# A two-layer feature-interaction network on one core: block sums taken straight from the PSUM bank, part sums on GpSimd, and first-layer steps at other places

### What is the reference?

```python
e = jnp.stack([tbl_f[ids[:, f]] for f in range(32)], axis=1)   # 512 x 32 x 32
prev = e
for W in (filter_0, filter_1):                                # 1024 x 128, 4096 x 128
    z = jnp.einsum('bhd,bmd->bhmd', e, prev).reshape(b, h * m, d)
    prev = relu(jnp.einsum('bpd,pn->bnd', z, W[0]))
    outs.append(prev)
z = jnp.sum(jnp.concatenate(outs, axis=1), axis=-1)           # 512 x 256
h = jnp.concatenate([z, dense_ctx], axis=1)
h = relu(h @ W_top1 + b_top1)
h = relu(h @ W_top2 + b_top2)
y = h @ W_top3
```

### What does the change do?

- The two chains of a block are joined by one small addition per block. The last step leaves its result in the PSUM bank, and the addition reads it there; it is issued after the first two steps of the next block. The bank is given back only after it. The wide addition per chunk is gone.
- The positive parts of a super are added up by GpSimd in three additions of halving width, at places 17, 23 and 27 of the next super's first chunk; VectorE's reduction is gone.
- Products, roundings, low parts and TensorE's products of the first layer stand at other places, as do the sums of u and the closing product.
- The dense inputs and weights of the tower are rounded in chunk 3, not chunk 1.

```diff
 A_BANKS = 2
 D_BANKS = 3
 ADDS = HALF
-CHAIN = 4 * HALF
+CHAIN = 4 * HALF + 1
+SUM = 4 * HALF
 
 
 
...
 Z1_KIND = "VVVV"
 
 X_AT = 0
-Z1_AT = (1, 6, 10, 13)
-Z1_HI_AT = (3, 6, 10, 16)
-Z1_LO_AT = (4, 8, 11, 15)
+Z1_AT = (1, 4, 9, 14)
+Z1_HI_AT = (3, 6, 13, 16)
+Z1_LO_AT = (3, 7, 12, 17)
 Z16_AT = 15
 ROUND_AT = 19
-Z16_LO_AT = 17
-L1_AT = (10, 13, 20, 21, 23)
-U_HI_AT = 22
+Z16_LO_AT = 18
+L1_AT = (7, 12, 15, 22, 23)
+U_HI_AT = 23
 U_AT = 23
-U_LO_AT = 25
-S1_AT = {(0, 26): 0, (1, 15): 1}
+U_LO_AT = 24
+S1_AT = {(0, 27): 0, (1, 0): 1}
 
 
 SORT_AT = 5
-SUM_AT = 13
-POS_AT = 18
-RED_AT = 20
-
-CLOSE_AT = 24
-S2_AT = 27
+POS_AT = 15
+PARTS_AT = (17, 23, 27)
+
+CLOSE_AT = 30
+S2_AT = 31
 
 
 def order(c):
...
 
 def chain_count(block, step):
 
-    return CHAIN * block + step + 1
+
+    if block == BLOCKS * CHUNKS - 1 and step == SUM:
+        return CHAIN * (block + 1)
+    if step == SUM:
+        return CHAIN * (block + 1) + 2
+    if block == 0:
+        return step + 1
+    return CHAIN * block + step + (step >= 2)
 
 
 def build_cin_tower(nc, tables, ids, dense_t, w0_a, w0_b, w0_a16, w0_b16, w1, w_top1, w_top1_dense, b_top1,
...
         w1_lo = sb("w1_lo", [128, F * N], F32R)
         t = sb("t", [128, 2, HALF, 4 * N])
         t_sum = sb("t_sum", [128, 2, 2 * N])
-        acc = sb("acc", [128, 2, 2, BLOCKS * N])
+        acc = sb("acc", [128, 2, 2 * N])
+        sums = sb("sums", [128, 2, BLOCKS * N])
         pos = sb("pos", [128, 2, BLOCKS * N])
         s2_parts = sb("s2_parts", [128, 2, N])
         ones = sb("ones", [SB, 4])
...
                 pool.tensor_tensor(t_sum[:, s, :], total[:, 0:2 * N], total[:, 2 * N:4 * N], ALU.add)\
                     .then_inc(pool_step, 1)
 
+            def add_parts(S, step):
+
+                last = S == SUPERS - 1
+                if step == 0 and not last:
+                    pool.wait_ge(pos_ready, 2 * S + 2)
+                    pool.tensor_tensor(pos[:, 0, :], pos[:, 0, :], pos[:, 1, :], ALU.add).then_inc(parts_step, 1)
+                if step == 1:
+                    if last:
+                        pool.wait_ge(pos_ready, 2 * S + 1)
+                    else:
+                        pool.wait_ge(parts_step, 3 * S + 1)
+                    pool.tensor_tensor(pos[:, 0, 0:2 * N], pos[:, 0, 0:2 * N], pos[:, 0, 2 * N:4 * N], ALU.add)\
+                        .then_inc(parts_step, 1)
+                if step == 2:
+                    pool.wait_ge(parts_step, 3 * S + (1 if last else 2))
+                    wait_count(pool, s2_summed, S - 1)
+                    pool.tensor_tensor(s2_parts[:, S % 2, :], pos[:, 0, 0:N], pos[:, 0, N:2 * N], ALU.add)\
+                        .then_inc(parts_step, 1)
+
             def low_z1(m, k):
 
                 pool.wait_ge(z1_hi_ready, z1_count(m, k, "VSP"))
...
                                 pool.wait_ge(plain_written, 16 * (S + 1))
                                 pool.wait_ge(sorted_ready, S + 1)
                             gather(S + 2, BLOCKS * e + b % BLOCKS)
+                    if c > 0 and e == 0 and n in PARTS_AT:
+                        add_parts(S - 1, PARTS_AT.index(n))
+                    if c == CHUNKS - 1 and n in PARTS_AT:
+                        add_parts(S, PARTS_AT.index(n))
                     if c + 1 < CHUNKS and n in Z1_LO_AT:
                         k = Z1_LO_AT.index(n)
                         if z1_kind(c + 1, k) == "P":
...
 
             def positive(c):
 
-                act.wait_ge(sum_ready, c + 1)
-                if c % 2 == 0:
-                    wait_count(act, parts_ready, c // 2)
-                act.activation(pos[:, c % 2, :], acc[:, c % 2, 0, :], ACT.Relu).then_inc(pos_ready, 1)
+                act.wait_ge(d_step, chain_count(BLOCKS * (c + 1) - 1, SUM))
+                wait_count(act, parts_step, 3 * (c // 2) if c % 2 == 0 else 0)
+                act.activation(pos[:, c % 2, :], sums[:, c % 2, :], ACT.Relu).then_inc(pos_ready, 1)
 
             def copy_s2(S):
 
...
                         sort_x(S + 1)
                     if c > 0 and n == POS_AT:
                         positive(c - 1)
-                    if c == 1 and n == 4:
+                    if c == 3 and n == 4:
 
                         act.wait_ge(dense_in, 32)
                         act.activation(dense_parts[:, :], dense[:, :], ACT.Copy).then_inc(dense_hi_ready, 1)
-                    if c == 1 and n == 7:
+                    if c == 3 and n == 7:
                         act.activation(wt1_dense_parts[:, :], wt1_dense[:, :], ACT.Copy).then_inc(dense_hi_ready, 1)
                         act.wait_ge(tower_in, 16 * 5)
 
...
                 dve.tensor_reduce(s1[:, to:to + SB // 2], u[:, few, :, :].rearrange("p s e i -> p s (e i)"), AX.X, ALU.add)\
                     .then_inc(s1_ready, 1)
 
-            def chain(b, which):
-
+            def last_product(b):
+                return P[:, bank_d(HALF * b + HALF - 1), 3 * N:4 * N]
+
+            def block_sum(b):
                 q = b % BLOCKS
-                return acc[:, b // BLOCKS % 2, which, N * q:N * q + N]
+                return sums[:, b // BLOCKS % 2, N * q:N * q + N]
 
             def add_tile(d):
 
...
                 if i == 0:
                     if (e, q) == (0, 0):
                         dve.wait_ge(xt_loaded[S % 2], 16 * (S // 2 + 1))
-                    if q == 0:
-                        wait_count(dve, pos_ready, 2 * S + e - 1)
                     dve.wait_ge(pool_step, ADDS * (b + 1))
                 for j in range(4):
                     step = 4 * i + j
-                    at = chain(b, j % 2)
+                    at = acc[:, b % 2, N * (j % 2):N * (j % 2) + N]
                     before = t_sum[:, b % 2, N * j:N * j + N] if step < 2 else at
+                    product = P[:, bank_d(d), N * j:N * j + N]
                     if step >= 2:
                         dve.wait_ge(d_step, chain_count(b, step - 2))
-                    dve.scalar_tensor_tensor(at, P[:, bank_d(d), N * j:N * j + N], x_of(S, e, q, 4 * HALF + step), before,
-                                             ALU.mult, ALU.add).then_inc(d_step, 1)
-
-            def add_sums(c):
-
-                dve.wait_ge(d_step, chain_count(BLOCKS * (c + 1) - 1, CHAIN - 1))
-                dve.tensor_tensor(acc[:, c % 2, 0, :], acc[:, c % 2, 0, :], acc[:, c % 2, 1, :], ALU.add).then_inc(sum_ready, 1)
-
-            def add_parts(S, chunks):
-
-                dve.wait_ge(pos_ready, 2 * S + chunks)
-                wait_count(dve, s2_summed, S - 1)
-                src = pos[:, 0:chunks, :].rearrange("p e (q n) -> p n (e q)", n=N)
-                dve.tensor_reduce(s2_parts[:, S % 2, :], src, AX.X, ALU.add).then_inc(parts_ready, 1)
-
-            def add_block(b):
+                    dve.scalar_tensor_tensor(product if step == CHAIN - 2 else at, product, x_of(S, e, q, 4 * HALF + step),
+                                             before, ALU.mult, ALU.add).then_inc(d_step, 1)
+                    if step == 1 and b > 0:
+                        add_sum(b - 1)
+
+            def add_sum(b):
+
+                c = b // BLOCKS
+                dve.wait_ge(d_step, chain_count(b, SUM - 1))
+                wait_count(dve, pos_ready, c - 1)
+                dve.tensor_tensor(block_sum(b), last_product(b), acc[:, b % 2, 0:N], ALU.add).then_inc(d_step, 1)
+
+            def add_part(b):
 
                 parts = s2_parts[:, (SUPERS - 1) % 2, :]
-                done = BLOCKS * (CHUNKS - 1)
-                dve.wait_ge(d_step, chain_count(b, CHAIN - 1))
-                dve.tensor_tensor(chain(b, 0), chain(b, 0), chain(b, 1), ALU.add).then_inc(last_sum, 1)
-                dve.wait_ge(last_sum, b - done + 1)
-                dve.wait_ge(parts_ready, SUPERS + b - done)
-                dve.scalar_tensor_tensor(parts, chain(b, 0), 0.0, parts, ALU.max, ALU.add).then_inc(parts_ready, 1)
+                q = b % BLOCKS
+                dve.wait_ge(d_step, chain_count(b, SUM))
+                if q == 0:
+                    dve.wait_ge(parts_step, 3 * SUPERS - 1)
+                else:
+                    dve.wait_ge(parts_last, q)
+                dve.scalar_tensor_tensor(parts, block_sum(b), 0.0, parts, ALU.max, ALU.add).then_inc(parts_last, 1)
 
             def low_w1(k):
                 dve.wait_ge(w1_hi_ready, k + 1)
...
                         d = d_tiles(c, n)
                         add_tile(d)
                         if c == CHUNKS - 1 and d % HALF == 0 and d > HALF * BLOCKS * (CHUNKS - 1):
-                            add_block(d // HALF - 1)
-                    if c > 0 and n == SUM_AT:
-                        add_sums(c - 1)
-                    if c > 0 and e == 0 and n == RED_AT:
-                        add_parts(S - 1, 2)
-                    if c == CHUNKS - 1 and n == RED_AT:
-                        add_parts(S, 1)
+                            add_part(d // HALF - 1)
                     if m < CHUNKS:
                         if n in Z1_AT:
```

(19 more changed lines are left out.)

### What does the profiler show before the change?

The page is one execution under the profiler, slowest core; times in us unless marked ns, Lnnn a source line. Parts: engine busy times, 40 slices in busy tenths (PEclk is TensorE's granted clock), DMA queues, the critical chain, the costliest instruction groups (busy, mean ns, idle before and its releaser), DMA issues.

```text
span 878.5 us, 14776 instructions
## 1 busy us (share of the span) xinstructions
PE 844.0 (96%) x3608; PEld 671.3 (76%) x3608; DVE 828.7 (94%) x2475; ACT 717.6 (82%) x2366; POOL 731.7 (83%) x646
## 2 busy tenths in 40 slices
PE   2698999999999999999999999999999999999997
PEld 2376888788788878878887878878787887888875
DVE  3388999999999999999999999999999999999975
ACT  3478888898888889888888988888898888888861
POOL 6487989888898989888998989899888989877741
PEclk9899999999999999999999999999999999999999
DMA  5890532608063260806235080623508071350000
GB/s 182 172 214 4 133 39 69 103 12 158 4 141 31 77 95 18 154 4 150 21 88 84 19 153 4 151 21 93 78 19 153 4 163 8 87 81 1 1 1 0
DMA packets 100568, 65.63 MB, mean 75 GB/s; under 512 B 75137, under 2 KB 86145, under 8 KB 96514
## 3 DMA queue, kind: packets, MB, share of 16 engines
q1 hardware_dynamic: 94274, 58.91, 34.9%
q0 software_dynamic: 4096, 2.11, 1.5%
q10 hardware_dynamic: 2112, 3.67, 1.2%
HBM read 59.40 MB, written 5.26 MB: 74 GB/s over the span
## 4 chain that ended last, share of the span: by engine, by line
PE 89%; DVE 3%; SPq 2%; DMA 2%; issue 1%; ACT 1%; POOL 1%; ACTq 0%; DVEq 0%
PE P L837 26%; PE P L840 25%; PE P L841 25%; PE acc L831 3%; PE acc L830 3%; PE acc L832 3%; DVE acc L707 1%; SPq L377 1%; POOL gathered L401 1%; PE acc L817 1%; PE x_ps L864 1%; PE acc L822 1%; ACT t L522 1%; DMA x_dram<-x_sorted 1%; DMA R<-x_dram 0%
## 5 line engine op out<-in xcount | busy, mean ns | idle before, releaser
L522 ACT ACTIVATE t<-P,xT 128x128 f32<-128x128 f32 x2048 | 582.5, 383 | 72.4 <-PE P L841 63.5
L411 POOL TENSOR_TENSOR t<-t 128x512 f32<-128x512 f32 x384 | 513.9, 1338 | 93.6 <-ACT t L522 80.6
L707 DVE SCALAR_TENSOR_TENSOR acc<-P,xT,acc 128x128 f32<-128x128 f32 x1792 | 492.6, 337 | 5.1 <-PE P L841 4.5
L837 PE MATMUL P<-w_hi,u_hi 128*128 128x512 f32 x1024 | 408.4, 399 | 9.2 <-ACT t L522 5.3
L840 PE MATMUL P<-w_lo,u_hi 128*128 128x512 f32 x1024 | 400.9, 391 | 0.0
L841 PE MATMUL P<-w_hi,u_lo 128*128 128x512 f32 x1024 | 400.0, 391 | 0.0
L837 PEld LDWEIGHTS P<-w_hi,u_hi 128*128 128x128 f32 x1024 | 192.2, 188 | 66.7 <-ACT t L522 12.4
L841 PEld LDWEIGHTS P<-w_hi,u_lo 128*128 128x128 f32 x1024 | 192.3, 188 | 42.4
L840 PEld LDWEIGHTS P<-w_lo,u_hi 128*128 128x128 f32 x1024 | 192.3, 188 | 38.8 <-issue 1.0
L401 POOL DMA_INDIRECT gathered<-tables,rows x128 | 123.7, 967 | 21.3 <-issue 7.0
L492 ACT ACTIVATE z_hi<-zb 128x512 fp32r<-128x512 f32 x120 | 72.2, 602 | 41.8 <-DVE zb L640 41.0
(11 more groups left out here) (97 smaller groups left out, 321.6 us busy)
## 6 DMA issues: line engine op xcount, KB each, us to landing
R<-x_dram SPq DMA_DIRECT2D x60, 512.0 KB, 8.6
X<-x_dram SPq DMA_DIRECT2D x136, 64.0 KB, 4.5
X<-x_dram SPq DMA_DIRECT2D x60, 128.0 KB, 2.5
w_raw<-w ACTq DMA_DIRECT2D x8, 256.0 KB, 6.0
gathered<-tables,rows POOLq DMA_INDIRECT x128, 2.4
x_dram<-x_sorted SPq DMA_DIRECT2D x32, 64.0 KB, 1.8
x_plain<-gathered SPq DMA_DIRECT2D x16, 128.0 KB, 1.7
xT<-x_plain SPq DMA_DIRECT2D x16, 128.0 KB, 11.3
```

The costliest lines, as they stand in the source:

```text
L411: pool.tensor_tensor(total, total, t[:, s, k, :], ALU.add).then_inc(pool_step, 1)
L522: op = act.activation(t[:, b % 2, i, N * j:N * j + N], P[:, a % A_BANKS, N * j:N * j + N], ACT.Copy, scale=x_of(S, e, q, 4 * i + j))
L707: dve.scalar_tensor_tensor(at, P[:, bank_d(d), N * j:N * j + N], x_of(S, e, q, 4 * HALF + step), before, ALU.mult, ALU.add).then_inc(d_ste ...
L837: pe.matmul(dst, hi, w1_hi[:, columns], start=True, stop=False)
```

### How fast was the old version?

| | before |
|---|---|
| median of 3 runs | 882.14 us (881.06 to 883.88) |
| profiled execution's own time | 880.27 us |
| its span | 878.5 us |
| busy: PE, DVE, ACT, POOL | 844.0, 828.7, 717.6, 731.7 us |
| granted TensorE clock, mean | 0.992 |
| chain that ended last | PE 89%, DVE 3% |

### Did it help?

Change in run time: +4.6%.

| | before | after |
|---|---|---|
| median | 881.89 us (881.06 to 883.88, 4 runs) | 922.68 us (922.32 to 924.37, 4 runs) |
| ratio, 95% interval | | 1.0463 (1.0441 to 1.0485) |
| span of the profiled execution | 878.5 us | 920.8 us |
| granted TensorE clock, mean | 0.992 | 0.970 |
| chain that ended last | PE 89%, DVE 3% | PE 56%, POOL 17%, DVE 14%, issue 8% |

A forecast was written before the change was run, and what follows sets the result against it. VectorE and TensorE, both 99.9% busy, set the pace; relieving VectorE makes TensorE the limit, 0.7 us less a super. 882 less 11 in the middle and 4 at the start gives 867 us, 857 to 877 in 8 of 10.

The forecast's parts named there:

- GpSimd ... has some 5 us idle, part of which isn't usable.: GpSimd's queue per super: three part-sum additions, 1.34, about 0.74 and 0.45 us, 2.5 us in all, set against its idle time.
- The way to the other side: GpSimd, 2.5 us later, delays ScalarE's buffers; tight third product stalls TensorE; 51.2 us period, near 886 us; slower 0.09.
- VectorE loses 2.4 us a super and TensorE becomes the limit: Middle: VectorE sheds 4.5 us, gains 2.1 us of block sums; TensorE then limits at 50.0 to 50.1 us a super.
- The forecast's 50.7 us for a super before: Middle, kernel before: 218 wide matmuls a super, at 434 in 100 us, last about 50.7 us.
- 2.6 us of wide additions against 2.1 us of block sums: VectorE, per super: two 1.28 us wide additions go; eight block sums of 128 columns come, 2.1 us.
- 3 to 4 us at the start: Start: rounding dense weights two chunks later removes TensorE's 4.16 us wait behind ScalarE, giving 3 to 4 us.
- The low part ahead of its rounding: Risk: VectorE's third low part stands one place ahead of the rounding it needs, its TensorE product three places behind it.
- the held bank: Risk: a bank is held for the block sum until two steps of the next block are through.
- 882 - 11 - 4: Total in us: 882 before, less 10 to 11 over some 15 supers, less 3 to 4 at the start; 867.

### Why was the prediction wrong?

The prediction was faster, 867 us in 857 to 877; measured were 922.68 us, against 881.89 before, a ratio of 1.046. The main cause is the place of GpSimd's third part sum. It stands at place 27 of each engine's common list, TensorE's closing product at place 30, and GpSimd runs more than three places behind TensorE there. So TensorE stood about 2.4 us once a super, 33.4 us in 15 gaps, and after ten of them it ran some 3.4 us at the lower level of its clock, 1.6 us more each time. With only the places of the second and third part sum moved, from 23 and 27 to 19 and 21, and not one instruction more or less, the kernel took 872.54 us: 50.1 us less (33.4 + 10 x 1.6 = 49.4).

**"GpSimd ... has some 5 us idle, part of which isn't usable."** This is the step that failed: GpSimd's 2.5 us of additions a super were booked at nothing, because they fit into its idle time. The load was right: the three additions took 1.30, 0.75 and 0.47 us, and they fit, at 93.6% busy, once they stood earlier (its additions of tiles went from 1.34 to 1.30 us at the same time, so that its busy time rose by only 1.6 us a super, 45.6 to 47.2). What the sum left out is that a queue is served in order. Before, GpSimd's lateness was absorbed by buffers: between 80 and 850 us the trace shows no engine waiting for it. The closing product is different: TensorE can't pass over it, and stops, and TensorE feeds all others. GpSimd's new additions, a tile addition of 1.3 us and a gather of 0.95 stood ahead of the product. The engine with room became the one that set the end, and it afterwards waited 2.8 us for the tiles that its own lateness had withheld, so its busy share fell and hid the cause.

**The way to the other side** was named with GpSimd's 2.5 us, but as a load that holds back ScalarE's buffers and VectorE's first steps, at 51.2 us a super and 886 us in the end. It was GpSimd, by another path, at a mean of 54.0 us a super (225.87 to 657.62 us is eight supers). The estimate of its size had no term for the clock, and none for a wait that TensorE can't run around.

**VectorE loses 2.4 us a super and TensorE becomes the limit: right in kind once the place was mended, too large in size.** With the part sums earlier a super took 50.3 us, 0.6 less than the 50.9 before, where 0.7 was forecast. TensorE's matmuls then showed no idle gap in the middle, and VectorE was 97% busy. VectorE's busy time of a super fell by 1.8 us (50.8 to 49.1), not by 2.4: the block sums took 277 ns each, not 267, the small steps 339 ns instead of 337, and the product with both operands in SBUF 980 ns instead of 682. As TensorE was the limit by then, this cost nothing. The forecast's 50.7 us for a super before is short by 0.2, and its own division doesn't give it: 218 wide matmuls at 434 in 100 us are 50.2 us, since the 434 hold the two closing matmuls of a super too (220 make 50.7).

**The gain had to come from GpSimd's share alone.** With the block sums, the new places and the later rounding, but the part sums left to VectorE, the kernel took 887.38 us, 0.6% slower than before. The prediction booked 2.6 us of wide additions against 2.1 us of block sums as a small gain; with what the new places brought it was a small loss. The product with both operands in SBUF went from 682 to 1,195 ns, as it now starts just after an addition of GpSimd's, and VectorE waited 0.3 us a super for ScalarE's rounding of the third product.

**3 to 4 us at the start: wrong.** The 4.16 us wait for the dense weights did go. But the subtractions for their low parts hold VectorE for 4.4 us, and the chunk to which they went had no more slack for them than the first one: TensorE stood 4.45 us before a first-layer product. Rounding them in chunk 1 again, with GpSimd's part sums at the earlier places, took 872.68 us against 872.54, and up to the tower at the end it was 1.6 us faster. This work has a price wherever it stands as one piece. The forecast's 882 - 11 - 4 is, with the place mended, 882 - 9 - 0.

**The low part ahead of its rounding, and the held bank**, the two other risks named, showed as waits of about 0.3 us for ScalarE's rounding and 0.3 to 0.4 us for the bank, once a super each, with the part sums at the earlier places. They didn't set the time there. With the part sums on VectorE, which was then the limit, the first of them was most of the 0.4 us by which a super grew.

### What carries over to other kernels?

Idle time on an engine says how much work it can take, not when it delivers. Before giving it a step, find who waits for that step, count how many places behind that waiter the engine runs at this point, and put the step ahead of the long instructions in its queue. If the waiter is the engine that feeds the others, a wait of 2 us costs more than 2 us, and the guilty engine looks idle afterwards; the trace names it in the one wait that recurs once a round.

### What did the runs show of the hardware?

A pause of TensorE of 2.4 us, after long work at full clock, was followed in ten cases of thirteen by some 3.4 us at 1.2 GHz, half of the full level (granted clock 0.50). It began between 0.2 us (657.86 after 657.62 us) and 1.7 us (173.17 after 171.47) after work went on. Pauses of the same length, in the same run, were followed by it or not; a super without it was 1.6 us shorter. With GpSimd's part sums put into the kernel before, pauses of 2.0 to 2.1 us were followed by it in eight cases of thirteen, at 1.4 us each.

VectorE's instructions with two SBUF operands stretch beside GpSimd's: 0.69 us for a subtraction of 64 rows while GpSimd issued a gather, but 3.63 us for two of 32 rows while GpSimd added tiles, and 682 against 1,195 ns for the same product at another place. The Trainium skill, "SBUF — State Buffer", section "SBUF: two separate sides", says that VectorE's instructions with two SBUF inputs and GpSimd's share a port pair as an exclusive lock, so that the later one blocks; the durations here agree. In the kernel before, the product started at 436.02 us, 0.2 us ahead of GpSimd's addition of a tile: it took its 0.68 us, and the addition 1.63 instead of about 1.3. In the changed kernel it started at 459.25, 0.1 us after a GpSimd addition: it took 1.19 us, and the addition its usual 0.74. The new block sum has one operand in PSUM, and was never longer than 293 ns.
